# A graph-attention block: residual of batches 2 and 3 added in PSUM, batch 0 and the adjacency by halves, other orders

**Trace summary.** How to read it: one execution, slowest core, us unless ns; L and a number is a source line. 1 busy time by engine, 2 the same in 40 slices (tenths; PEclk the granted TensorE clock), 3 DMA queues, 4 the chain that set the end, 5 groups by cost and what they waited for, 6 DMA issues and landing times.

```text
span 145.2 us, 3264 instructions; the slowest of 8 cores (144.5 to 145.2 us)
## 1 busy us (share of the span) xinstructions
PE 135.9 (94%) x996; PEld 126.7 (87%) x996; DVE 121.5 (84%) x406; ACT 115.0 (79%) x274; POOL 53.2 (37%) x54
## 2 busy tenths in 40 slices
PE   6999999999999999999999999999999999979920
PEld 2478869989999999999999999999999999959710
DVE  1348999899999999996998499979988489689982
ACT  4378997798999999989978996999989972185500
POOL 2104998309168501076106503045340240400630
PEclk9999999999999999999999999999999999999995
DMA  5889975000000000000000000000200000002022
GB/s 100 198 238 304 275 181 117 6 0 0 5 0 2 0 5 0 2 0 0 5 2 0 5 0 2 0 2 5 72 2 0 5 0 0 0 5 72 0 72 75
DMA packets 6707, 6.38 MB, mean 44 GB/s; under 512 B 801, under 2 KB 6562, under 8 KB 6690
## 3 DMA queue, kind: packets, MB, share of 16 engines
q1 hardware_dynamic: 6690, 6.17, 15.7%
HBM read 5.12 MB, written 1.05 MB: 43 GB/s over the span
## 4 chain that ended last, share of the span: by engine, by line
PE 71%; SPq 12%; DMA 5%; issue 3%; ACT 3%; DVE 2%; POOLq 1%; DVEq 0%; POOL 0%; ACTq 0%
PE bank L451 40%; PE bank L613 16%; PE bank L469 8%; DMA beta_r<-in_L_gnn_ln_beta_dram 5%; PE bank L460 4%; PE bank L572 3%; SPq L254 2%; SPq L262 2%; SPq L249 2%; SPq L230 1%; SPq L243 1%; ACT p_all L966 1%; DVE p_all L1298 1%; POOLq L34 1%; SPq L258 1%
## 5 line engine op out<-in xcount | busy, mean ns | idle before, releaser
L966 ACT ACTIVATE p_all<-z_all,negm 128x256 f32<-128x256 f32 x40 | 19.9, 502 | 0.4 <-DVE negm L1429 0.4
L955 ACT ACTIVATE z_all<-z_all,f 128x256 f32<-128x256 f32 x40 | 17.9, 503 | 0.7 <-DVE m L1419 0.5
L1419 DVE CUSTOM_DVE_ANT_0 z_all<-bank,mask 128x256 f32<-128x256 f32 x40 | 14.5, 421 | 3.3 <-PE bank L572 1.9
L451 PE MATMUL bank<-pt_hi,wh_hi 128*128 128x256 f32 x64 | 13.6, 293 | 0.0
L1473 DVE SCALAR_TENSOR_TENSOR hh_all<-p_all,bank 128x512 f32<-128x512 f32 x16 | 10.8, 683 | 3.3 <-ACT p_all L1000 3.2
L613 PE MATMUL bank<-wo_hi,ht_hi 128*128 128x258 f32 x64 | 13.3, 289 | 0.0
L1257 DVE TENSOR_TENSOR pt_lo<-bank,pt_hi 128x512 fp32r<-128x512 f32 x17 | 11.6, 686 | 2.0 <-ACT pt_hi L982 1.9
L613 PE MATMUL bank<-wo_lo,ht_hi 128*128 128x258 f32 x64 | 12.9, 283 | 0.0
L451 PE MATMUL bank<-pt_hi,wh_lo 128*128 128x256 f32 x64 | 12.7, 279 | 0.0
L333 POOL TENSOR_TENSOR rs<-ve,neg_half 128x2 f32<-128x2 f32 x8 | 5.7, 714 | 17.6 <-DVE ve L1314 17.6
L451 PE MATMUL bank<-wv_hi,h2t_hi 128*128 128x344 f32 x48 | 11.8, 327 | 0.0
(11 more groups left out here) (169 smaller groups left out, 416.4 us busy)
## 6 DMA issues: line engine op xcount, KB each, us to landing
z_all<-in_L_gnn_W_heads_dram SPq DMA_DIRECT2D x4, 256.0 KB, 7.4
hh_all<-in_L_gnn_W_out_dram SPq DMA_DIRECT2D x1, 1024.0 KB, 9.4
x_all<-in_x_dram SPq DMA_DIRECT2D x3, 256.0 KB, 6.6
out_dram<-x_all SPq DMA_DIRECT2D x3, 256.0 KB, 2.6
wij<-in_L_gnn_W_t_dram SPq DMA_DIRECT2D x2, 256.0 KB, 4.7
w_f<-in_L_gnn_w_dram SPq DMA_DIRECT2D x2, 256.0 KB, 7.9
x_all<-in_x_dram SPq DMA_DIRECT2D x2, 128.0 KB, 2.4
p_all<-in_adj_t_dram SPq DMA_DIRECT2D x1, 256.0 KB, 4.4
```

Of the source, the lines that this page charges most:

```text
L451: last = nc.tensor.matmul(dst, lhs, rhs, start=(fresh and step == 0 and m == 0), stop=(ends and closing and step == 1 and m == len(passes) ...
L955: nc.scalar.activation(z[h][:, i, :], z[h][:, i, :], ACT.Prelu, bias=f1, alpha=SLOPE).then_inc(leaky_ready[h], 1)
L966: last = nc.scalar.activation(p[h][:, i, :], z[h][:, i, :], ACT.Exp, bias=m, accum_out=rsum[h][:, b, i, :])
L1419: last = nc.vector.tensor_tensor_reduce(z[h][:, i, :], tiles(BANK_ROWS[k][b])[:, h % 2, :], mask[:, i, :], 1.0, -3e38, ALU.add, ALU.max, m ...
```

**Old kernel.**

- time, median of 3 (lowest to highest): 147.25 us (147.15 to 147.4)
- the profiled execution's own time: 146.98 us
- its span on the slowest core: 145.2 us (cores: 144.5 to 145.2)
- PE busy: 135.9 us, 94% of the span, 996 matmuls
- DVE busy: 121.5 us, 84%, 406 instructions
- ACT busy: 115.0 us, 79%, 274 instructions
- POOL busy: 53.2 us, 37%, 54 instructions
- granted TensorE clock, mean of the core: 0.987

**Task.**

```
h = relu(layernorm(x));  deg = adj.sum(1)
x = x + deg[:,None] * (h @ Wi.T + b) + adj @ (h @ Wj.T)
h = relu(layernorm(x))
for each of 4 heads:                      # masked attention among 256 nodes
    Wh = h @ W_heads[i];  e = leaky_relu(f1[:,None] + f2[None,:])
    head[i] = elu(softmax(where(adj > 0, e, -1e9)) @ Wh)
out = elu(the same attention with W_out on the joined heads)
y = relu(out @ w1 + b1) @ w2 + b2 + out
x = x + layernorm(y) * gamma + beta       # x is 32 x 256 x 256, float32
```

**Modification.** The diff is cut. Three things are done. The adjacency is loaded, converted and transposed in two halves, and batch 0's first normalisation is done tile by tile (`GROUPS`), with 14 matmuls on zeros at the start for 18, and four more before `features(2, 0)`. For units 2, 3 and 4 the residual is added in PSUM by a matmul of the identity with `ob2`, ahead of the last product, and the statistics and the multiplication by gamma read PSUM. Beside that the PSUM banks, the orders of all engines' lists and the engine of some calls are changed; most of these lines are left out below.

```diff
-        BANK_SPREAD = [0, 4, 6, 5]
+        BANK_SPREAD = [4, 6, 7, 2]
...
-        HEAD_ORDER = [[3, 1, 2, 0], [3, 1, 2, 0], [1, 2, 3, 0], [3, 0, 1, 2]]
+        HEAD_ORDER = [[3, 1, 2, 0], [3, 1, 2, 0], [1, 2, 3, 0], [0, 3, 2, 1]]
...
+        SUMMED_FIRST = 2
+
+        GROUPS = [(0, range(i, i + 1)) for i in range(NT)] + [(b, range(NT)) for b in range(1, BATCHES)]
...
             def load_adjacency():
-                sp.dma_start(adj_i, adj_t.rearrange("(t p) m -> p t m", p=P)).then_inc(adj_in, 16)
+                for i in range(NT):
+                    sp.dma_start(adj_i[:, i, :], adj_t[i * P:(i + 1) * P, :]).then_inc(adj_in[i], 16)
...
             def turn_adjacency():
                 pe.wait_ge(constants, CONST_IDENT)
-                pe.wait_ge(ad_full, 1)
-                turn_over(tiles(BANK_AD), adj_f).then_inc(ad_psum, 1)
+                for i in range(NT):
+                    pe.wait_ge(ad_full[i], 1)
+                    last = turn_over(tiles(BANK_AD), adj_f, range(i, i + 1))
+                last.then_inc(ad_psum, 1)
...
+            def add_residual(u):
+
+                ts = unit(u)[1]
+                pe.wait_ge(constants, CONST_IDENT)
+                pe.wait_ge(ob2_ready, u + 1)
+                for i in ts:
+                    nc.tensor.matmul(tiles(BANK_Y[u])[:, i, :], ident[:, :], ob2[:, i, :], start=(i == ts[0]), stop=False)
...
-            warm_up(18, 0)
+            warm_up(14, 0)
             turn_adjacency()
             gathered(0)
-            pe.wait_ge(degrees, 2)
-            spread_a(0)
             turn_h1(0)
             spread_bias()
-            spread_a(1)
+            spread_a(0)
             own_products(0)
             neighbour_products(0)
+            spread_a(1)
+            spread_a(2)
+            pe.wait_ge(degrees, 2)
             turn_h1(1)
-            spread_a(2)
             gathered(1)
-            pe.wait_ge(x1_ready, 1)
+            own_products(1)
             spread_a(3)
-            own_products(1)
             neighbour_products(1)
             pe.wait_ge(deg_b_ready, 2)
+            gathered(2)
             turn_h2(0)
-            pe.wait_ge(columns1_ready, 2)
+            pe.wait_ge(x1_ready, 1)
             turn_h1(2)
-            gathered(2)
+            pe.wait_ge(columns1_ready, 1)
+            warm_up(2, 4)
+            warm_up(2, 4)
             pe.wait_ge(columns1_ready, 3)
             features(2, 0)
...
             pe.wait_ge(hh_ready[3], 4)
+            add_residual(2)
+            pe.wait_ge(hh_ready[2], 4)
             ffn_hidden(2)
...
             ffn_hidden(3)
             ffn_hidden(4)
+            add_residual(3)
             ffn_output(3)
+            add_residual(4)
             ffn_output(4)
...
             statistics_1(0)
+            statistics_1(1)
             shift_1(0)
-            adjacency_full()
+            adjacency_full(0)
+            shift_1(1)
+            adjacency_full(1)
+            adjacency_high()
+            own_scaled(0)
             adjacency_low()
-            statistics_1(1)
             setup_mask()
+            statistics_1(2)
...
-            ffn_residual(2)
             statistics_3(2)
             times_gamma(2)
             output(2)
-            ffn_residual(3)
-            ffn_residual(4)
             statistics_3(3)
+            times_gamma(3)
             statistics_3(4)
-            times_gamma(3)
+            output(3)
             times_gamma(4)
-            output(3)
             output(4)
```

More of the change, by code:

```diff
@@ L122, in gnn_block_kernel @@
         BANK_BIAS = 3
-        BANK_SPREAD = [0, 4, 6, 5]
[L124 to L135, removed]
-        HEAD_ORDER = [[3, 1, 2, 0], [3, 1, 2, 0], [1, 2, 3, 0], [3, 0, 1, 2]]
+        BANK_SPREAD = [4, 6, 7, 2]
+        BANK_H1T = [2, 0, 5, 7]
+        BANK_AH = [1, 1, 3, 3]
+        BANK_X1 = [5, 0, 2, 6]
+        BANK_H2T = [1, 6, 7, 6]
+        BANK_L2 = [2, 4, 0, 4]
+        BANK_OT = [2, 5, 7, 2, 6]
+        BANK_FF = [6, 2, 2, 7, 2]
+        BANK_Y = [4, 0, 3, 0, 1]
+        BANK_WH = [[4, 0, 5, 2], [0, 4, 2, 6], [6, 2, 0, 2]]
+        BANK_ROWS = [[3, 7, 7, 7], [7, 2, 0, 0], [7, 3, 2, 6]]
+        BANK_PT = [[3, 1, 7, 3, 0], [3, 4, 7, 4, 0], [7, 4, 0, 6, 0], [2, 0, 1, 7, 0], [6, 1, 7, 0, 1]]
+        BANK_PV = [[4, 1, 1, 5, 0], [6, 7, 6, 4, 0], [7, 4, 7, 2, 0], [6, 7, 0, 3, 0], [7, 5, 1, 4, 5]]
+        HEAD_ORDER = [[3, 1, 2, 0], [3, 1, 2, 0], [1, 2, 3, 0], [0, 3, 2, 1]]
         def tiles(k):
@@ L149, in gnn_block_kernel @@
         wij_in = [sem(f"wij{f}_in") for f in range(2)]
-        adj_in, b_l0_in, a_heads_in, wo_in, late_in = (sem(n + "_in") for n in ("adj", "b_l0", "a_heads", "wo", "late"))
+        adj_in = [sem(f"adj{i}_in") for i in range(NT)]
+        b_l0_in, a_heads_in, wo_in, late_in = (sem(n + "_in") for n in ("b_l0", "a_heads", "wo", "late"))
         LATE_IN = 6 * 16
@@ L157, in gnn_block_kernel @@
         zeros_ready, deg_b_ready = (sem(n) for n in ("zeros_ready", "deg_b_ready"))
-        ad_full, ad_psum, ad_hi, ad_lo_mask = (sem(n) for n in ("ad_full", "ad_psum", "ad_hi_done", "ad_lo_and_mask"))
+        ad_full = [sem(f"ad_full{i}") for i in range(NT)]
+        ad_psum, ad_hi, ad_lo_mask = (sem(n) for n in ("ad_psum", "ad_hi_done", "ad_lo_and_mask"))
         AD_LO, AD_MASK = 1, 2
@@ L189, in gnn_block_kernel, with group_of @@
                              "y_psum", "y_ready", "yg_ready", "out_ready", "out_stored"))
+        SUMMED_FIRST = 2
+        GROUPS = [(0, range(i, i + 1)) for i in range(NT)] + [(b, range(NT)) for b in range(1, BATCHES)]
+        def group_of(b, i):
+            return i if b == 0 else b + NT - 1
         def head_landed(h):
@@ L333, in rstd, with rstd_1 @@
                 nc.gpsimd.tensor_tensor(rs[:, b], ve[:, b], neg_half[:, :].unsqueeze(2), ALU.pow).then_inc(ready, 1)
-            def rstd_1(b):
-                rstd(rs1, ve1, moments1, rstd1, b)
+            def rstd_1(g):
+                b, ts = GROUPS[g]
+                t = slice(ts[0], ts[-1] + 1)
+                pool.wait_ge(moments1, 3 * g + 3)
+                nc.gpsimd.tensor_tensor(rs1[:, b, t], ve1[:, b, t], neg_half[:, t].unsqueeze(2), ALU.pow).then_inc(rstd1, 1)
             def rstd_2(b):
@@ L380, in out_plus_b2 @@
                 pool.wait_ge(late_in, LATE_IN)
-                pool.wait_ge(y_ready, b)
+                if b - 1 < SUMMED_FIRST:
+                    pool.wait_ge(y_ready, b)
+                else:
+                    pool.wait_ge(y_psum, b)
                 pool.wait_ge(hh_ready[LAST], u + 1)
@@ L394, in _ @@
             rstd_1(1)
+            rstd_1(2)
             x_plus_bias(1)
-            rstd_1(2)
+            rstd_1(3)
             wij_low(0)
@@ L402, in _ @@
             wij_low(1)
-            rstd_1(3)
+            rstd_1(4)
             rstd_2(1)
@@ L413, in _ @@
             rstd_2(3)
+            normalise(0, 1)
             normalise(2, 1)
@@ L418, in _ @@
             x1_plus_beta(2)
+            w1_low()
             normalise(0, 2)
-            w1_low()
             w2_low()
             ht_low(2, 1)
+            normalise(2, 2)
             out_plus_b2(0)
+            x1_plus_beta(3)
             hidden_low(0)
-            x1_plus_beta(3)
             rstd_3(0)
+            normalise(3, 3)
             ht_low(0, 2)
@@ L498, in gathered @@
             def gathered(b):
[L500 to L503, removed]
+                if b < WHOLE_FIRST:
+                    for j in range(NT):
+                        pe.wait_ge(ad_full[j], 1)
+                        pe.wait_ge(h_full, NT * b + j + 1)
+                        for f in range(DT):
+                            last = nc.tensor.matmul(tiles(BANK_AH[b])[:, f, :], h_f[:, j, f * P:(f + 1) * P], adj_f[:, j, :],
+                                                    start=(j == 0 and f == 0), stop=(j == NT - 1 and f == DT - 1))
                 else:
@@ L506, in gathered @@
                     pe.wait_ge(h1_hi, b + 1 - WHOLE_FIRST)
[L507 to L511, removed]
+                    outs = [(tiles(BANK_AH[b])[:, f, :], f == 0,
+                             [(parts(h1_s, slice(None), j, slice(f * P, (f + 1) * P)), parts(ad_s, slice(None), j, slice(None)))
+                              for j in range(NT)]) for f in range(DT)]
+                    last = products(outs, "lhs", h1_lo, b + 1 - WHOLE_FIRST)
+                last.then_inc(ah_psum, 1)
             def turn_h1(b):
@@ L644, in ffn_output @@
                     pe.wait_ge(f_hi, u + 1)
-                outs = [(tiles(BANK_Y[u])[:, i, :], i == ts[0],
+                outs = [(tiles(BANK_Y[u])[:, i, :], i == ts[0] and u < SUMMED_FIRST,
                          [(ff_w[:, f, i * P:(i + 1) * P], w2_f[:, f, :]) if whole else
@@ L702, in _ @@
             head_out(1, 0)
+            turn_p(0, 0)
             pe.wait_ge(z_ready[1], 2)
-            turn_p(0, 0)
             turn_p(3, 0)
@@ L743, in _ @@
             features(1, 2)
+            pe.wait_ge(wh_lo[0], 3)
             turn_h2(3)
```

(172 more changed lines are left out.)

32 lines of the change are left out of this document (9 added, 23 removed).

**Estimate beforehand.** TensorE was taken to bound the kernel wherever the change acts. 147.25 us less 0.5 for the start and 0.5 for the end gave 146.25 us; predicted 146.2 us, range 145.1 to 147.3.

**Outcome.** Run time went down by 0.64%.

The changed kernel took 146.3 us (median of 22 runs) against 147.19 us for the kernel before (22 runs, interleaved with it). The ratio is 0.9936, 95% interval 0.9924 to 0.9947: about 0.94 us faster. Two runs of each kernel at about 161 us show a chip in a slower state and are left out of the ratio.

A forecast was written before the change was run, and what follows sets the result against it.

The forecast's parts named there:

- the start: First transposes: 14 zero matmuls and halved loading let them begin about 0.9 us sooner, 0.5 us of it kept.
- the end: Last output: 1.1 us gone from addition and waiting statistics, less 0.5 us for identity matmuls, so 0.5 us gained.
- the new orders: Middle of the kernel: they move work between engines without removing any, counted as nothing.
- the two matmuls with the identity that delay the last product: Kernel's end: about 0.25 us each on TensorE, delaying the end by up to 0.5 us.
- the addition: Kernel's end: the last residual addition is gone, 0.34 us until the statistics begin.
- statistics that no longer wait: Kernel's end: the last half's statistics no longer wait for the other half's, 0.74 us (139.33 to 140.07).
- The two identity matmuls of batch 2: Towards the end: two of the four added identity matmuls fall into a wait of TensorE.
- The four late matmuls on zeros: At the wait for the weight columns: free where TensorE would have waited anyway, at worst returning 0.9 us.
- The way to slower: Full stretch: VectorE falls behind, TensorE waits, late zero matmuls add: about 147.9 us; slower by over 0.2% had chance 0.14.

The follow-up runs named there:

- the end alone: Kernel before, with only the residual of units 2, 3 and 4 added in PSUM and VectorE's last calls interleaved: 0.9957 of before, 0.63 us faster.
- the end put back: Changed kernel with the residual of units 2, 3 and 4 added by VectorE and its calls in the old order: 0.9988 of before, 0.18 us faster.

**Why the prediction was right in its time and not in its split.**

**The main cause.** The change gains 0.94 us, and most of it, 0.6 to 0.8 us, comes from the last microseconds, where the residual in PSUM and the interleaved order of VectorE's last calls work together. With the end alone the kernel took 0.9957 of the time before, 0.63 us less; with the end put back, and all the rest of the change kept, 0.9988, 0.18 us less. The forecast of 146.2 us lay 0.1 us from the measured 146.3 us. That closeness is in part luck: the forecast added 0.5 us for the start, 0.5 us for the end and nothing for the new orders. The end was worth more, the new orders cost something, and the two misses cancel.

**The end, forecast 0.5 us: the mechanism held, the size was too small.** The forecast charged up to 0.5 us for the two matmuls with the identity that delay the last product; in the mean over the cores, from the last hidden product's start to the last product's end it took 4.00 us before and 4.62 us after, so they cost 0.62 us. It credited 1.08 us behind the last product, 0.34 for the addition and 0.74 for statistics that no longer wait, which less 0.5 is nearer to 0.6 than to the 0.5 it wrote down. From there to VectorE's last output it took 3.63 us before and 2.30 us after, a gain of 1.33 us. The two identity matmuls of batch 2 were free, as forecast: from the start of batch 2's transposes near 126.4 us (`turn_out(2)`) to the last hidden product it took 8.39 us with them and 8.39 us in the kernel with the end put back. (With the end alone, on the old orders, that stretch grew from 8.46 to 8.59 us.)

What the forecast left out is the store. In the old order both halves' outputs are computed back to back, in the new one the first half's output is ready before the second's is computed, and the span ends 2.18 us after the last output instead of 2.42 us. In the five profiled kernels with the interleaved order it was 2.18 to 2.28 us, in the three with the old order 2.31 to 2.51 us. That the two stores get in each other's way less when they leave apart is the likely reason; no run took it apart. The sum is 0.71 + 0.24 = 0.95 us in the profiled executions, and 0.6 to 0.8 us by the timed runs. The Trainium skill, "DMA: Bandwidth & Descriptors", "Anatomy of one DMA — SWDGE (gpsimd) path", puts the fixed part of a transfer at about 2 us, most of it the receipt of the write. These stores are issued by SyncE, so it is another path; the median from issue to landing of the two small stores, in the mean over the cores, was 1.9 us before and 1.7 us after.

**The two parts of the end are not additive**, which the forecast's sum of terms treated them as. Interleaved with VectorE's addition kept, the kernel before gained 0.29 us (0.01 to 0.57 us by the interval). Its profile shows no gain up to the last output, since the last addition (139.25 us on one core) had to wait for unit 3's statistics and gamma. With the residual in PSUM and the old order, nothing measurable was left of the whole change (0.9993 of before), since VectorE idled 0.46 us for TensorE and then did both gammas and both outputs in a row, 1.7 us. Taking the addition away makes the interleaving free, and the interleaving fills the wait that the residual's matmuls make.

**The start, forecast 0.5 us kept of 0.9: this held.** With 18 matmuls on zeros put back for 14, and all the rest of the change kept, the kernel took 0.997 of the time before instead of 0.9936, 0.5 us more. In the profiles of before and after the transposes start 1.26 us apart, but the profiles scatter here: over the four profiled kernels with 14 matmuls on zeros their mean start is 6.07 to 6.46 us, over the four with 18 it is 6.96 to 7.33 us, and the two groups are 0.94 us apart, as forecast. Of the 1.19 us between the changed kernel and itself with 18, 0.54 us was left at the first features product; on five of eight cores TensorE lost 0.43 to 0.60 us at 15 us, waiting for ScalarE's `hs`, the rows of batch 1 scaled by the degrees. From the first features product on nothing more of it was lost. The four late matmuls on zeros are free, as the forecast held possible: without them TensorE waited 0.83 to 0.86 us in their place, for GpSimd's low part of the first layer's weights, and the time stayed the same within its interval.

**The new orders, forecast as nothing: this is the step that failed.** They cost time between 7 and 37 us. With 18 zeros in both kernels, the changed one starts the transposes no later (7.26 us against 7.33 us in the mean) and yet `turn_out(2)`, the transposes ahead of batch 2's last layers, 0.50 us later (126.94 us against 126.44 us). By the timed runs the price is 0.2 us (the changed kernel with 18 zeros against the end alone) to 0.3 us (0.50 for the zeros and 0.77 for the end make 1.27, and 0.94 was measured), with intervals as wide as that, but the profiles show it clearly. The halves in which the adjacency and batch 0 come, which no run tests by themselves, are in these numbers. Most of the cost lies between the first features product and the first product behind `wh_lo`, VectorE's low part of those features. All five kernels with the new orders take 12.12 to 12.16 us for this on each of their 40 profiled cores, whether TensorE comes to it at 23.8 us or at 25.5 us. The three kernels with the old orders take 11.64 to 11.84 us on 19 of 24 cores. This is core 6 of the kernel before and then of the changed kernel, each from its timeline:

```profile
35.92 0.87 DVE L1404 SCALAR_TENSOR_TENSOR wh_lo<-bank,wh_hi 128x688 fp32r<-128x688 f32 x1
36.44 0.60 PE L469 MATMUL bank<-ident,hs 128*128 128x128 f32 x4
36.85 0.58 PE L451 MATMUL bank<-wv_hi,h2t_hi 128*128 128x344 f32 x2
```

```profile
35.28 0.87 DVE L1441 SCALAR_TENSOR_TENSOR wh_lo<-bank,wh_hi 128x688 fp32r<-128x688 f32 x1
35.59 0.60 PE L490 MATMUL bank<-ident,hs 128*128 128x128 f32 x4
36.20 0.30 PEld L472 LDWEIGHTS bank<-wv_hi,h2t_hi 128*128 128x128 f32 x2 [0.25 <-DVE wh_lo L1441]
36.21 0.58 PE L472 MATMUL bank<-wv_hi,h2t_hi 128*128 128x344 f32 x2
```

The first features product starts at 25.18 us on this core before and at 24.07 us after, a lead of 1.11 us, and 0.64 us of it is left at the last line shown. VectorE's `wh_lo` came sooner too, but not by as much, and TensorE waits for it. This wait takes back no lead, as `wh_lo` has no time of its own: it ends 12.06 to 12.12 us after the first features product on all 40 cores, and a TensorE that starts later has the same wait later. From this product to `turn_out(2)` every core of every kernel takes 89.8 to 90.0 us: there the orders are worth nothing, as forecast. Which of the moved calls costs the half microsecond was not taken apart.

**What the old orders had against them.** On the other five of their 24 cores, two of them in the kernel before, the same stretch took 12.42 to 13.63 us. There ScalarE waits 0.74 to 1.96 us for the load of the last weights and constants, and its part of the features, and with it `wh_lo`, comes later. This is core 1 of the kernel before:

```profile
26.36 1.15 ACT L846 ACTIVATE w_hi<-w_f 128x512 fp32r<-128x512 f32 x2 [0.74 <-DMA beta_r<-in_L_gnn_ln_beta_dram]
29.25 0.88 DVE L1404 SCALAR_TENSOR_TENSOR wh_lo<-bank,wh_hi 128x688 fp32r<-128x688 f32 x1 [0.70 <-ACT wh_hi L946]
```

The change moves this conversion of the last weights behind the first features in ScalarE's list. It starts there at 29.9 us or later, and none of the 40 cores waits for the load. That lowers the price of the new orders in the mean of this stretch from 0.5 to 0.28 us.

**The way to slower** that was named, VectorE behind in its full stretch, new waits of TensorE there, and the four late matmuls on top, was real in part: new waits of TensorE for VectorE stand behind the 0.2 to 0.3 us above (0.5 us in the profiles), while the late matmuls were free.

**What to carry to other kernels.**

At the end of a kernel, count the last chain over all engines and the store together: an addition moved to an idle engine pays only with an order of the other engine's calls that uses the gap, and see whether the last two stores leave together. Do not count a new order of calls as free because it moves work without adding any: hold everything else and look at the distance between two fixed calls of the engine that sets the pace. A stretch in which that engine is busy 100% of the time can still be half a microsecond longer. Compare means over cores, not the slowest core of one run with that of another, when the cores start a microsecond apart.

**What the runs showed of the hardware.**

VectorE's reads from PSUM cost no more than those from SBUF here: two statistics of 128x256 took 0.76 us from the bank and 0.75 us from SBUF, two multiplications by gamma 0.86 and 0.88 us. The Trainium skill, "VectorE: DVE Perf Modes", "Why PSUM operands drop a tier", says that a PSUM operand holds float32 to 1x; by that rule operations that already run at 1x from SBUF lose nothing, and these rows agree.

The same 18 matmuls on zeros, begun at 1.18 us on every core, took 5.73 to 6.92 us in the profile of the kernel before. They run 0.43 us apart at first and about 0.2 us apart later; the step came at 5.0 us on core 1 and at 7.1 us on core 6, and the granted clock in the rows reads 1.00 on both sides of it. On core 6 the adjacency was converted at 5.98 us, and TensorE turned to it only at 7.93 us; on core 1 it did so at 6.90 us:

```profile
1.18 6.92 PE L476 MATMUL bank<-zeros 128*128 128x512 bf16 x18 [1.18 <-DVE zeros L1229]
5.55 0.43 DVE L1233 CAST ob<-p_all 128x512 f32<-128x512 int32 x1
7.93 0.60 PE L469 MATMUL bank<-ident,ob 128*128 128x128 f32 x4
```
